# Audio tower with attention and routed experts on one core: the order of VectorE's steps in four slots of the attention group

**Profile.** One profiled execution on the slowest core, in us unless ns is written; L12 is line 12 of the kernel. 1 busy time (PEld: TensorE's weight loads), 2 busy tenths in 40 slices (PEclk: granted clock), 3 DMA queues, 4 the chain that ended last, 5 costly groups with the idle time before them and its releaser, 6 DMA issues. The chain is left out here.

```text
span 1078.8 us, 24219 instructions
## 1 busy us (share of the span) xinstructions
PE 1022.5 (95%) x8364; PEld 951.7 (88%) x8365; DVE 621.7 (58%) x1610; ACT 509.1 (47%) x1129; POOL 420.8 (39%) x535
## 2 busy tenths in 40 slices
PE   5995999999999999999999799999999999999998
PEld 5994788888888888888888699999999999999998
DVE  3665666767777676867757666334443343453565
ACT  3552555444544545445444455445554454554352
POOL 2001231344252443425343150606662626533885
PEclk9996999999999999999999799999999999999999
DMA  9615999900010000001001152341443134311655
GB/s 193 128 41 199 361 345 344 312 16 17 29 29 28 23 34 12 16 28 29 28 19 35 35 180 74 133 137 59 137 136 107 58 136 136 136 45 45 164 148 143
DMA packets 104628, 115.32 MB, mean 107 GB/s; under 512 B 29856, under 2 KB 94848, under 8 KB 104576
## 3 DMA queue, kind: packets, MB, share of 16 engines
q1 hardware_dynamic: 75936, 73.82, 22.4%
q0 software_dynamic: 18176, 29.12, 9.4%
q10 hardware_dynamic: 10464, 11.70, 3.3%
HBM read 51.53 MB, written 62.95 MB: 106 GB/s over the span
## 5 line engine op out<-in xcount | busy, mean ns | idle before, releaser
L1296 POOL TENSOR_TENSOR prob<-prob,rc 93x372 f32<-93x372 f32 x128 | 103.0, 804 | 308.2 <-DVE rc L1175 307.7
L1851 DVE TENSOR_TENSOR act_s<-up_ps,act_s 128x384 fp32r<-128x384 f32 (+1 forms) x168 | 81.6, 492 | 177.2 <-ACT up_ps L1698 176.0
L908 PE MATMUL pj_ps<-xg,wA 128*128 128x372 f32 x768 | 152.7, 346 | 5.5 <-DVE split L744 3.6
L1696 ACT ACTIVATE act_s<-up_ps 128x384 fp32r<-128x384 f32 (+1 forms) x168 | 73.7, 439 | 149.4 <-PE up_ps L1589 144.9
L908 PEld LDWEIGHTS pj_ps<-xg,wA 128*128 128x128 f32 x768 | 129.4, 191 | 14.5 <-DVE split L744 4.7
L1069 ACT ACTIVATE probT<-t_ps 93x372 f32<-93x372 f32 x128 | 60.6, 474 | 93.4 <-PE t_ps L929 92.8
L894 PE MATMUL pj_ps<-wB,xg 128*93 128x512 f32 x384 | 102.7, 403 | 0.8 <-ACT h_s L666 0.8
L1179 DVE TENSOR_TENSOR oT<-o_ps,oT 128x372 fp32r<-128x372 f32 x64 | 34.7, 543 | 105.8 <-ACT oT L1074 105.8
L1589 PE MATMUL up_ps<-rx,wB 128*128 128x256 f32 (+1 forms) x576 | 86.4, 309 | 0.6 <-issue 0.6
L1603 PE MATMUL dn_ps<-wB,act_s 128*128 128x256 f32 x720 | 85.5, 279 | 0.0
L1589 PEld LDWEIGHTS up_ps<-rx,wB 128*128 128x128 f32 x576 | 83.6, 188 | 1.5 <-issue 0.8
(11 more groups left out here) (201 smaller groups left out, 1955.4 us busy)
## 6 DMA issues: line engine op xcount, KB each, us to landing
slots<-zeros SPq DMA_DIRECT2D x8, 3072.0 KB, 23.5
y_rows<-zeros SPq DMA_DIRECT2D x5, 2688.0 KB, 20.0
rows_in<-slots SPq DMA_DIRECT2D x22, 384.0 KB, 3.5
y_rows<-rows_out ACTq DMA_DIRECT2D x22, 384.0 KB, 2.5
raw<-in_L_ffn_routed_up POOLq DMA_DIRECT2D x7, 1024.0 KB, 5.4
raw<-in_L_ffn_routed_down POOLq DMA_DIRECT2D x7, 1024.0 KB, 8.2
ln_out<-split SPq DMA_DIRECT2D x8, 744.0 KB, 3.2
frames<-in_x SPq DMA_DIRECT2D x8, 400.0 KB
```

The source lines that it names most:

```text
L908: ins = pe.matmul(pj_ps[:, t, 0:N], wA[:, wp, at:at + P], xg[:, dp, m, :], start=(k == 0), stop=(k == 5))
L1296: pool.tensor_tensor(p, p, rc[:, u % 2, :].unsqueeze(2).broadcast_to([TP, 4, SL]), ALU.mult).then_inc(scaled, 1)
L1696: act.activation(act_s[:, HI, f, 0:width], up_ps[:, f % 4, 0:width], ACT.Gelu).then_inc(ract_hi, 1)
L1851: dve.tensor_tensor(act_s[:, LO, f, 0:width], up_ps[:, f % 4, 0:width], act_s[:, HI, f, 0:width], ALU.subtract).then_inc(ract_lo, 1)
```

**Starting point.**

| what | value |
|---|---|
| median of 3 runs | 1080.13 us (1080.03 to 1081.01) |
| the profiled execution's own time | 1080.4 us |
| its span in the trace | 1078.8 us |
| PE busy | 1022.5 us, 95% |
| DVE busy | 621.7 us, 58% |
| ACT busy | 509.1 us, 47% |
| POOL busy | 420.8 us, 39% |
| granted clock of PE, mean | 0.983 |

**Reference program.**

```python
h = _L0_tok_ref(x, W1, b1, W2, b2, gamma, beta)           # (32, 93, 256)
h = h + attn(_layernorm(h), kernel, WO)                   # 16 heads of 64, scale 1/(64*64*16)
h = h + ffn(_layernorm(h), sh_up, sh_down, rt_up, rt_down, router_w)

# attn:  q, k, v = x @ kernel[0..2];  p = softmax(q k^T * scale);  out = (p v) @ WO
# ffn:   probs = softmax(x @ router_w)                    # 8 experts
#        top_k_prob, top_k_idx = top_k(probs, 2)
#        out = expert(x, shared) + sum over the top 2 of prob * expert(x, routed) + x
# expert: gelu(x @ up) @ down, inner width 1024
```

**Patch.** Four moves in VectorE's program; the operations are the same. In slot 8 the normed rows of the second layer norm are written, and in slot 10 they are added to `h`, ahead of `take_o` (the low half of the attention output) and no longer behind it. In slot 13 the router's steps `index` and `expert` stand behind the two `lo` and no longer around the sum. In slot 14 the sum of head 13 stands ahead of `shift(g, 14)` and no longer behind it.

```diff
-                    plan = {11: ("max", "shift", ""), 12: ("sum", "recip", "scale top"), 13: ("index", "expert", "masks both"),
+                    plan = {11: ("max", "shift", ""), 12: ("sum", "recip", "scale top"), 13: ("", "", "index expert masks both"),
                             15: ("", "", "pick slots")}
...
                     for s in range(NU):
+                        early = s == NU - 2
+                        if early:
+                            total(g, s - 1)
                         if s % 2 == 0:
                             shift(g, s)
...
-                        if s >= 1:
+                        if s >= 1 and not early:
                             total(g, s - 1)
-                        elif behind:
+                        elif behind and not early:
                             total(g - 1, NU - 1)
...
+                        if behind:
+                            if s == 8:
+                                normalise(dve, g, 1, g - 1, x_rows)
+                            if s == 10:
+                                keep(dve, g - 1, x_rows)
                         if s % 2 == 0 and s >= 4:
                             take_o(g, s // 2 - 2)
...
-                            if s == 8:
-                                normalise(dve, g, 1, g - 1, x_rows)
                             if s == 9:
                                 for m in reversed(range(MC)):
                                     lo(dve, g, 1, m, g - 1)
                             if s == 10:
-                                keep(dve, g - 1, x_rows)
                                 handed(dve, g)
```

**Estimate beforehand.** TensorE was taken to bound the kernel: 0.4 + 0.28 + 0.2 + 0.2 + 0.5 us of waits a group, less 0.3 us, some 1.25 us over seven groups, 8.7 us, giving 1071.4 us from 1080.1, range 1067.5 to 1075.5 us.

**Outcome.** Faster: a run takes 0.75% less time than it did.

The changed kernel took 1072.71 us (median of 4 runs, 1070.59 to 1073.95) against 1080.08 us before in the same comparison: a ratio of 0.9925, 95% interval 0.9913 to 0.9937, 7.4 us less. The forecast was 1071.4 us with a range of 1067.5 to 1075.5.

What follows compares the result with a forecast made beforehand.

Steps and rivals of the forecast that it cites:

- TensorE sets the pace and only its waits can be saved: Middle attention group of 64 us: TensorE nearly always busy; ending its few waits saves 1.5 to 1.6 us before a deduction.
- The rows of slots 8 and 10 fit into VectorE's idle time: VectorE idles 2.16 and 3.69 us ahead of two low halves, so both steps cost nothing; the first ends a 0.4 us wait.
- The addition of slot 10 is worth 0.28 + 0.2 us: Moved addition brings later steps up to 0.95 us forward, ending 0.28 us hidden in twelve projections and a 0.2 us probabilities wait.
- Indices behind the low halves end 0.2 us: Router indices placed behind the low halves end TensorE's 0.2 us wait for the low half of the next group's input.
- The sum of slot 14 is worth about 0.5 us: Sum ahead of the shift takes most of the remaining 0.6 us of waits for probabilities, counted as 0.5 us a group.
- 0.3 us lost, since VectorE is dense from slot 12 to 15 and frees the rank tile's bank only a little sooner: Slots 12 to 15: VectorE has hardly any idle time, so 0.3 us a group is taken off the saving.
- The split wait stays at 0.53 us: Split of the normed rows: a chain from TensorE over ScalarE and VectorE back, only moving forward whole; 0.53 us stays.
- The way to slower by the later shift of slot 14: Later shift delays ScalarE's exponential, output's high half and transposes, 0.7 us or more a group, about 1085 us; slower: chance 0.04.
- the one by which each wait counts at its own price: Theory B: each ended wait is worth its own earlier price, whatever other parts do; slot 14's sum 0.33 us a group.
- The other, by which waits in one chain swallow one another: Theory A: parts lean on each other at later VectorE waits; undoing slot 13 loses nothing, slot 10 about 0.3 us a group.

**Why the prediction was right, and where its terms were off.**

The measured outcome is 7.4 us less (1080.08 to 1072.71 us, ratio 0.9925, interval 0.9913 to 0.9937). Its main cause is that VectorE's steps, in another order, end earlier where TensorE waited for them: a middle attention group went from 64.09 to 62.84 us, 1.25 us shorter. VectorE did no less work (621.7 and 621.9 us busy). With one move undone at a time, the sum of slot 14 cost 2.03 us a group, the normed rows of slot 8 0.47 us, the added rows of slot 10 0.27 us and the indices of slot 13 0.03 us.

- **TensorE sets the pace and only its waits can be saved.** Right. By the starts of TensorE's instructions in one group near 400 us, 0.33 us went at the normed rows, 0.13 us at their split, 0.27 us inside twelve projections (2.59 to 2.32 us), 0.26 and 0.33 us at the two waits for probabilities and 0.45 us in slot 14 at the low half of the next input. 0.53 us came new in slot 15. That is 1.24 us, against 1.25 us of the group's length.
- **The rows of slots 8 and 10 fit into VectorE's idle time.** Right. The idle time ahead of the low half in slot 10 fell from 3.69 to 2.83 us, and the low half still began as soon as ScalarE had written the high one. With the rows of slot 8 put back alone, the kernel took 1074.63 us and the group 0.47 us more, where the forecast had 0.4 us.
- **The addition of slot 10 is worth 0.28 + 0.2 us.** The mechanism was right and both waits went, but the term was too large: with it put back alone both waits returned, yet the group grew by only 0.27 us (1074.04 us). The wait for probabilities in slot 15 had held part of the gain.
- **Indices behind the low halves end 0.2 us.** The wait went, its worth did not come. With the old order put back alone TensorE lost 0.72 us in slot 14 and had 0.69 us back in slot 15, and the kernel took 1072.31 us, the same. This is the step that failed in the sum: a wait that ends ahead of another one in the same chain was counted at its full price.
- **The sum of slot 14 is worth about 0.5 us.** Right in size: alone on the kernel before it gave 0.50 us a group (1077.60 us, ratio 0.9966). What was not seen is what it protects. The other three moves without it made the kernel slower than before, 1083.61 us (ratio 1.0033). TensorE came 0.90 us earlier to probabilities that came only 0.21 us earlier, stood 1.27 us in place of 0.57 us, and in the groups after the earliest had its clock halved behind that. The fall costs 1.52 us. Without it the group of 64.87 us would be 63.35 us, 0.74 us below the kernel before, and 0.50 us from the sum added gives 1.24 us, the gain of the whole change. These last two steps are worked out, not run.
- **0.3 us lost, since VectorE is dense from slot 12 to 15 and frees the rank tile's bank only a little sooner.** The mechanism was right, the size too small. The list of waits has 0.26 us new for that bank, but by the starts slot 15 lost 0.53 us (2.21 to 2.74 us from the projections to the scores). With the rank tile taken ahead of the low half of slot 14 that fell to 2.27 us, and the group by 0.43 us (1069.97 us).
- **The split wait stays at 0.53 us.** Nearly: it fell to 0.40 us.
- **The way to slower by the later shift of slot 14.** It did not come. ScalarE's exponential waited 0.97 us for that shift in the trace, and no wait of TensorE followed from it.

That the sum came out at 1.25 us a group, as measured, is luck in part. Slot 15 lost 0.53 us where 0.3 us was forecast, and the second wait for probabilities gave 0.33 us and not 0.5 us. The split, counted at nothing, gave 0.13 us, and slot 14 gave 0.45 us and not 0.2 us, which about made up for both. Counting it seven times was too much: the first and the last of the six group lengths fell by 0.90 and 1.16 us, so that the six together fell by 7.1 us, and the medians show 7.4 us for the 8.7 us of the forecast.

Of the two main accounts, set down before the runs, of how the moves work together, the one by which each wait counts at its own price fails at slots 13 and 10. The other, by which waits in one chain swallow one another, holds there. But it had the loss of the sum of slot 14 at 0.75 us a group where 2.03 us was measured: 1.52 us of that is the clock and 0.51 us the sum itself.

**What to carry to other kernels.**

Put a step that needs nothing new ahead of a wait and not behind it: it is free there, and all that follows comes forward. Price waits along the chain, not one by one: a wait that ends is worth only what the next wait behind it does not take back, and the next one may be a buffer that nobody waited for before. Read such a loss from start to start as well, since the listed idle time can be half of it (0.26 us of 0.53 us here). And when an engine is brought forward, its partner at the last wait must be too, or the engine stands longer in one piece, which can cost its clock beside the time.

**What the runs showed of the hardware.**

The granted clock fell behind an idle time of only 1.27 us, and late: about 1 us of work at full clock came first, then some 3.5 us at 0.51, though TensorE was busy all through, and then full clock again. An idle time of 1.28 us at the same place in the earliest group brought no fall, and one of 0.57 us, in each middle group of the kernel before, brought none (granted clock 1.00 from 264 to 520 us). Why the one and not the other was not tested. The same wait can thus be worth its length in one group and more than twice that in the next.
